# Delta rule: four steps at a time with keys and values transformed beforehand, against two steps at a time

## The chip, the cores and the metric

The kernel runs on one core of one Trainium2 chip. The metric is the device time of one execution in microseconds (us). Engines are called PE (TensorE, matmul), DVE (VectorE), ACT (ScalarE), POOL (GpSimd) and SP (SyncE, which here only issues DMAs).

## What is computed

The program is a chain of layers on 16 sequences of 256 tokens with 128 channels: a sparse mixture of experts, attention, the same sparse mixture again, a dense mixture, the delta-rule layer, and the dense mixture again. The change is in the delta-rule layer alone. Its core, cut to what matters:

```python
def step(S, inp):                      # S: [batch, 16 heads, 8, 8], starts at zero
    qt, kt, vt, at, bt = inp           # kt, qt of length 1; at, bt sigmoid gates per head
    Sk = jnp.einsum('bhde,bhe->bhd', S, kt)
    S_new = at * S - at * bt * Sk[..., :, None] * kt[..., None, :] + bt * vt[..., :, None] * kt[..., None, :]
    ot = jnp.einsum('bhd,bhde->bhe', qt, S_new)
    return (S_new, ot)
_, O = jax.lax.scan(step, S0, (q, k, v, a, bgate))     # 256 steps, one after the other
return O @ Wo.T + bo
```

## The kernel before

A prologue (projections, a short convolution, norms, gates) leaves keys, values, queries and gates in SBUF with one partition for each pair of a sequence and an index of 0 to 7: 128 partitions, each with two heads (index g, 2 values). A state is 2 x 8 x 8 = 128 numbers per partition (names g, d, e). Then comes the scan over 256 steps, and at its end a round of DMAs that turns the output from heads to channels, a projection by TensorE, and an addition to x.

The scan before, in `delta_vector`, goes two steps at a time (`block_steps`, lines 1551 to 1604). A pair is 12 DVE instructions, two of each kind because the heads are done apart so that one can wait for the instruction before the last: products of the state with two transformed keys (line 1582), their sums, which are u (1585), the second u corrected by the first (1588), outer products of u with the keys into a PSUM bank (1593), and the two new states (1598, four instructions). 16 steps are called a half (HB); POOL works by halves (`delta_gpsimd`): `gather` and `weigh` make the next-but-one half's tables, and `halves` forms query times state for 16 steps (line 1670, 2048 elements per partition) and adds the products in three further instructions (1676 twice, 1683). ACT copies two key tables per half into PSUM (1457, 1458). TensorE does nothing in the scan. The order is written out by hand with semaphores; `Fori` loops repeat a block of 32 steps 7 times after the first. A DMA round in three stretches of the time axis (`STRETCHES`, 0 to 128, 128 to 224, 224 to 256) moves the output as it gets ready (lines 1323 and 1326), and `delta_tensor` adds the bias (1395, 1399) and projects (1403) in two slices.

The kernel's instructions that a sentence can't name are printed here, with the line numbers of the profile.

## Time and profile before

| what | us |
|---|---|
| median of 3 runs | 1864.97 (1864.25 to 1870.04) |
| the profiled execution, its own time | 1867.9 |
| its span, first to last instruction | 1866.1 |
| DVE busy | 1241.7 (67%) |
| PE busy | 1245.4 (67%) |
| POOL busy | 844.6 (45%) |
| ACT busy | 714.8 (38%) |

The profiled execution's own time is 1.8 us above its span and 2.9 us above the median. Busy shares are means over layers with different limits; the stretch of the scan has to be looked at by itself. In the rows further down, a group of instructions reads: line, engine, operation, output <- inputs, shapes, count | busy us in total, mean ns of one | idle time of the engine just before them and what ended it. Tile names: `s_m_memory` holds keys, values and states, `s_scratch` and `s_prod` are working space, `bank` is PSUM, `s_qS` the products of query and state.

### The profile page before, as it was taken

To read this page: it belongs to the slowest core of one execution; us is meant where nothing else is said; L and a number is where in the kernel's file an instruction comes from. 1 tells how busy PE (TensorE), PEld (TensorE's weight loads), DVE (VectorE), ACT (ScalarE), POOL (GpSimd) and SP (SyncE) were. 2 spreads that over 40 slices of the span, in tenths; PEclk is the share of its full clock that TensorE was granted. 3 is DMA by queue.
4 is the path that set the end of the run, shared out by engine and by line. 5 is a ranking of instruction groups with operands and counts; after the bars stand their busy time and mean duration, and the time that the engine had idled before them with its cause. 6 is when DMAs were issued, how large, how long until landed. Compare 5 with 4: busy or idle time off the path is not lost.

```text
span 1866.1 us, 23784 instructions
## 1 busy us (share of the span) xinstructions
PE 1245.4 (67%) x6177; PEld 929.4 (50%) x6177; DVE 1241.7 (67%) x4089; ACT 714.8 (38%) x1476; POOL 844.6 (45%) x843
## 2 busy tenths in 40 slices
PE   4049769999999957957889998910001000599998
PEld 3048637776676646845667764400001000377776
DVE  7325466667776653536788766579999988466765
ACT  2137534444444425735565644500000000256564
POOL 3755580322231124555777550045555555165554
PEclk9999968999898978978999998955555555599999
DMA  9123210000000002320000004910001001000000
GB/s 339 48 70 104 82 36 4 21 18 18 15 24 12 12 15 82 103 70 18 20 19 16 1 1 92 182 19 1 1 1 46 1 1 35 11 7 6 11 11 12
DMA packets 85250, 73.98 MB, mean 40 GB/s; under 512 B 18111, under 2 KB 78915, under 8 KB 83588
## 3 DMA queue, kind: packets, MB, share of 16 engines
q1 hardware_dynamic: 76068, 55.59, 11.5%
q0 software_dynamic: 8192, 16.79, 3.1%
q8 instruction: 44, 0.72, 0.2%
q14 instruction: 82, 0.67, 0.1%
q10 hardware_dynamic: 864, 0.20, 0.1%
HBM read 37.43 MB, written 35.13 MB: 39 GB/s over the span
## 4 chain that ended last, share of the span: by engine, by line
PE 60%; DVE 21%; issue 9%; POOL 5%; DMA 3%; ACT 2%; DVEq 0%; ACTq 0%; SPq 0%; POOLq 0%
PE bank L645 7%; PE bank L646 7%; PE bank L647 7%; PE bank L918 5%; PE bank L945 5%; DVE s_m_memory L1598 5%; POOL slots_in L1888 4%; PE bank L2078 3%; PE bank L2080 3%; PE bank L2079 3%; PE bank L929 3%; DVE s_scratch L1585 2%; DVE s_scratch L1588 2%; DVE bank L1593 2%; PE bank L1369 2%
## 5 line engine op out<-in xcount | busy, mean ns | idle before, releaser
L359 POOL TENSOR_TENSOR s_h_low<-s_hf,s_h_high 128x512 fp32r<-128x512 f32 (+1 forms) x288 | 353.0, 1230 | 300.8 <-ACT s_h_high L355 300.1
L1888 POOL DMA_INDIRECT slots_in<-s_queries,s_to_slot x128 | 127.8, 999 | 365.8 <-DVE s_to_slot L1838 329.5
L583 ACT ACTIVATE s_ga<-bank 128x512 f32<-128x512 f32 x192 | 114.7, 597 | 189.2 <-PE bank L647 187.2
L355 ACT CAST s_h_high<-s_hf 128x512 fp32r<-128x512 f32 (+1 forms) x288 | 169.9, 590 | 28.7 <-DVE s_hf L1999 19.1
L1041 ACT ACTIVATE s_scratch<-bank,s_negm 128x128 f32<-128x128 f32 (+1 forms) x320 | 108.4, 408 | 161.6 <-DVE s_negm L1127 160.9
L645 PE MATMUL bank<-s_x_high,s_m_high 128*128 128x512 f32 x384 | 159.5, 415 | 0.0
L646 PE MATMUL bank<-s_x_low,s_m_high 128*128 128x512 f32 x384 | 155.2, 404 | 0.0
L647 PE MATMUL bank<-s_x_high,s_m_low 128*128 128x512 f32 x384 | 154.6, 403 | 0.0
L1403 PE MATMUL bank<-s_wo,s_scratch 128*128 128x128 f32 x64 | 13.4, 404 | 206.5 <-DMA s_scratch<-by_channel_o 206.5
L918 PE MATMUL bank<-s_scratch 128*128 128x512 f32 x224 | 133.3, 679 | 0.9 <-ACT s_scratch L1022 0.9
L1670 POOL TENSOR_TENSOR s_qS<-s_m_memory,s_scratch 128x2048 f32<-128x2048 f32 x16 | 64.9, 4056 | 149.9 <-DVE s_m_memory L1598 149.9
L1457 ACT COPY bank<-s_k_half 128x256 f32<-128x256 f32 x16 | 6.0, 376 | 322.4 <-POOL s_scratch L1660 322.4
L1403 PEld LDWEIGHTS bank<-s_wo,s_scratch 128*128 128x128 f32 x64 | 13.0, 314 | 209.6 <-DMA s_scratch<-by_channel_o 208.1
L1127 DVE TENSOR_REDUCE s_negm<-bank 128x2 f32<-128x512 f32 (+1 forms) x112 | 77.1, 688 | 58.3 <-PE bank L921 57.7
L1399 PE MATMUL bank<-s_bo,s_ones 1*128 1x512 f32 x8 | 7.2, 1076 | 156.8 <-DMA s_scratch<-by_channel_o 156.8
L945 PEld LDWEIGHTS bank<-s_Vx,s_scratch 128*128 128x128 f32 x896 | 110.6, 194 | 0.6
L945 PE MATMUL bank<-s_Vx,s_scratch 128*128 128x9 f32 x896 | 109.6, 250 | 0.0
L1900 POOL DMA_INDIRECT s_qS<-slots_out,s_of_slot x96 | 91.5, 953 | 38.6 <-issue 24.6
L1598 DVE SCALAR_TENSOR_TENSOR s_m_memory<-s_m_memory,s_scratch,bank 128x64 f32<-128x64 f32 x512 | 108.6, 269 | 0.4 <-DVE s_m_memory L1598 0.2
L645 PE MATMUL bank<-s_h_high,s_m_high 128*128 128x512 f32 x192 | 101.1, 527 | 3.2 <-POOL s_h_low L359 3.2
L507 DVE TENSOR_TENSOR s_hf<-s_ga,bank 128x512 f32<-128x512 f32 x64 | 43.9, 687 | 88.6 <-PE bank L647 69.2
L507 DVE TENSOR_TENSOR s_hf<-s_gg,bank 128x512 f32<-128x512 f32 x128 | 88.0, 687 | 22.1 <-PE bank L647 15.4
(292 smaller groups left out, 3499.0 us busy)
## 6 DMA issues: line engine op xcount, KB each, us to landing
s_qS<-slots_in SPq DMA_DIRECT2D x32, 256.0 KB, 3.1
slots_out<-s_ab_s SPq DMA_DIRECT2D x32, 256.0 KB, 2.4
slots_in<-s_hf SPq DMA_DIRECT2D x5, 1024.0 KB, 11.1
s_m_weights<-m_weights SPq DMA_DIRECT2D x3, 1024.0 KB, 13.6
s_m_weights<-m_weights SPq DMA_DIRECT2D x1, 2304.0 KB
s_x<-x SPq DMA_DIRECT2D x4, 512.0 KB, 10.7
slots_in<-s_queries,s_to_slot POOLq DMA_INDIRECT x128
s_qS<-slots_in SPq DMA_DIRECT2D x16, 128.0 KB, 2.3
```

The lines of the kernel that those rows point to most:

```text
L355: return copy(high, whole)
L359: return eng.tensor_tensor(low, whole, high.bitcast(F32), ALU.subtract)
L507: nc.vector.tensor_tensor(hf[:, j % NH, :], factor[:, j % 2, :], B[j % 2][:], ALU.mult).then_inc(q.h_ready, 1)
L583: nc.scalar.activation(ga[:, j % 2, :], A[j % 2][:], mix.func).then_inc(q.ga_ready, 1)
L645: pe.matmul(out, mix.high[:, k, j, :], high, start=start, stop=False)
L646: pe.matmul(out, mix.high[:, k, j, :], low, start=False, stop=False)
L647: return pe.matmul(out, mix.low[:, k, j, :], high, start=False, stop=stop)
L918: pe.matmul(S3, qa, ka, start=True, stop=False)
L945: ins = pe.matmul(Oh[:, tile, 4 * g + r0 + i, :], PTs[:, u % 2, c * P:(c + 1) * P], Vx[:, ktile + k, 4 * g + r0 + i, :], start=(k == 0), s ...
L1041: ins = nc.scalar.activation(Pr[:, u % 2, seg], SC[u % 2][:, seg], ACT.Exp, bias=negm[:, u % 2, i:i + 1])
L1598: linked(nc.vector.scalar_tensor_tensor(out=state(j + k)[:, g], in0=state(j + k - 1)[:, g], scalar=a_half[:, half, g, t + k:t + k + 1], in ...
L1888: nc.gpsimd.indirect_dma_start(slots_in, bass.IndirectOffsetOnAxis(to_slot[:, t, k:k + 1], 0), xn_ring[:, m, t % TPC, :], None).then_inc(q ...
```

## The change

The scan goes four steps (a portion, 64 of them) at a time. The coefficients of the triangle between the steps of a portion are solved beforehand: POOL multiplies pairs of keys (`pair_products`), TensorE sums them over the 8 elements by matmuls with the identity (`sum_pairs`), DVE weighs the sums (`pair_coefs`), POOL inverts the small triangle (`invert`) and multiplies keys and values by it (`kv_products`), and TensorE sums these products into two PSUM banks, W and U (`sum_kv`). ACT copies U, negated, as the ninth element beside the products (`fill_slots`). A portion is then four DVE instructions (`step`): products of the state with four W (line 1731, 512 elements), sums over nine, which are u (1734, 576 elements to 64), outer products of u with weighed keys (1744, 512), and the sum over five of these outer products and the decayed old state (1748, 640 elements to 128). ACT makes the decayed state (`decay_state`, two instructions). The heads are done together.

Outputs: POOL multiplies queries by the states at the starts of the portions (`output_products`, 2048 elements a half) and queries by u, TensorE sums both (`sum_qS`, `sum_qu`), DVE weighs (`out_coefs`), POOL multiplies by keys (`key_products`), TensorE adds these (`sum_ck`), ACT takes the output out of PSUM (`take_output`). All loops of the scan are written out. The third head-to-channel DMA stretch now waits for the second to have landed, and each output column is taken one half-index later (`+ 1`). The bias matmuls of both slices stand ahead of the wait for the DMAs, and behind the wait for the last output. Waits and semaphores in the prologue are merged, with the same order of work.

```diff
-SB = 32
-HB = SB // 2
+HB = 16
+HALVES = T // HB
+CS = 4
+CPH = HB // CS
+STEPS = T // CS
...
-        outer = bank[7][:, 0:4 * DH * DH].rearrange("p (g t d e) -> p g t d e", g=2, t=2, d=DH)
-        keys_of = [[bank[6 - half][:, w * 2 * DH * HB:(w + 1) * 2 * DH * HB].rearrange("p (g e t) -> p g e t", g=2, e=DH) for w in range(2)] for half in range(2)]
...
+        BLOCKS = ((0, 3), (12, 2), (20, 1))
+        PER = 24
...
+        WU = [bank[k][:].rearrange("p (t w g e) -> p t w g e", w=2, g=2, e=DH) for k in range(2)]
+        keys = bank[2][:].rearrange("p (h t g e) -> p h t g e", h=2, g=2, e=DH)
...
-                sp.wait_ge(q.o_taken, end_t // HB)
+                sp.wait_ge(q.o_taken, end_t // HB + 1)
+                wait_for(sp, q.o_moved, 32 * k)
...
+            def sum_kv(h):
+                pe.wait_ge(q.kv_ready, h + 1)
+                wait_for(pe, q.u_ready, CPH * (h - 1))
+                wait_for(pe, q.slots_ready, h - 1)
+                for w in range(2):
+                    rows = WU[h % 2][:, :, w].rearrange("p t g e -> p g e t")
+                    pe.matmul(rows, ident[:], kv_in[:, :, w], start=(w == 0), stop=False)
+                for w in range(2):
+                    rows = WU[h % 2][:, :, w].rearrange("p (c t) g e -> p (g e) c t", t=CS)
+                    for l, (_, n) in enumerate(BLOCKS):
+                        ins = pe.matmul(rows[:, :, :, CS - n:CS], ident[:], kv_prods[l][:, :, w].rearrange("p g e c t -> p g (e c t)"), start=False, stop=(w == 1 and n == 1))
+                ins.then_inc(q.wu_ready, 1)
...
+                for d in range(DH):
+                    ins = pe.matmul(O_of[h % 2].rearrange("p c t x -> p c (t x)"), ident[:], qS_of[:, :, d].rearrange("p c t g e -> p c (t g e)"),
+                                    start=(d == 0), stop=False)
...
+            for h in range(HALVES + 2):
+                if h + 1 < HALVES:
+                    sum_kv(h + 1)
+                if h % 2 == 0 and h + 2 < HALVES:
+                    sum_pairs(h // 2 + 1)
+                if 1 <= h <= HALVES:
+                    sum_qS(h - 1)
+                    sum_qu(h - 1)
+                if h >= 2:
+                    sum_ck(h - 2)
...
+            pe.wait_ge(q.o_taken, HALVES + 1)
             for k in range(SLICES):
-                if k == 0:
-                    for m in range(4):
-                        pe.matmul(bank[m][:], ones[0:1, :], bo[:], start=True, stop=False)
-                pe.wait_ge(q.o_loaded, 16 if k == 0 else 16 * len(STRETCHES))
-                if k:
-                    for m in range(4):
-                        pe.matmul(bank[4 + m][:], ones[0:1, :], bo[:], start=True, stop=False)
+                for m in range(4):
+                    pe.matmul(bank[4 * k + m][:], ones[0:1, :], bo[:], start=True, stop=False)
+                pe.wait_ge(q.o_moved, 32 if k == 0 else 32 * len(STRETCHES))
...
+            def decay_state(c):
+                act.wait_ge(q.state_ready, c + 1)
+                for g in range(2):
+                    ins = nc.scalar.activation(terms[:, CS, :, g], states[:, c % RING, :, g], ACT.Identity, scale=decay[:, g, c, CS - 1:CS])
+                ins.then_inc(q.decayed, 1)
...
+            for h in range(HALVES):
+                for c in range(CPH):
+                    decay_state(h * CPH + c)
+                    if c == 0 and h >= 1:
+                        turn_u(h - 1)
+                    if c == 1 and h >= 3:
+                        take_output(h - 3)
+                if h + 1 < HALVES:
+                    fill_slots(h + 1)
...
-                    for g in range(2):
-                        after(2)
-                        keys = keys_of[half][0][:, g, :, pair].rearrange("p e (t o) -> p t o e", o=1).broadcast_to([P, 2, DH, DH])
-                        over_t = before[:, g].rearrange("p (o d) e -> p o d e", o=1).broadcast_to([P, 2, DH, DH])
-                        linked(nc.vector.tensor_tensor(prods[half][:, pair, g, :, 0:DH], over_t, keys, ALU.mult))
-                    for g in range(2):
-                        after(2)
-                        linked(nc.vector.tensor_reduce(u_s[:, g], prods[half][:, pair, g], AX.X, ALU.add))
-                    for g in range(2):
-                        after(2)
-                        linked(nc.vector.scalar_tensor_tensor(out=u_s[:, g, 1], in0=u_s[:, g, 0], scalar=kk_half[:, half, g, t // 2:t // 2 + 1],
-                                                              in1=u_s[:, g, 1], op0=ALU.mult, op1=ALU.subtract))
-                    for g in range(2):
-                        after(2)
-                        keys = keys_of[half][1][:, g, :, pair].rearrange("p e (t o) -> p t o e", o=1).broadcast_to([P, 2, DH, DH])
-                        linked(nc.vector.tensor_tensor(outer[:, g], u_s[:, g].rearrange("p t (d o) -> p t d o", o=1).broadcast_to([P, 2, DH, DH]),
-                                                       keys, ALU.mult))
-                    for k, op in enumerate((ALU.subtract, ALU.add)):
-                        for g in range(2):
-                            after(2)
-                            linked(nc.vector.scalar_tensor_tensor(out=state(j + k)[:, g], in0=state(j + k - 1)[:, g],
-                                                                  scalar=a_half[:, half, g, t + k:t + k + 1], in1=outer[:, g, k],
-                                                                  op0=ALU.mult, op1=op))
...
+            def out_coefs(h):
+                v.wait_ge(q.qu_summed, h + 1)
+                wait_for(v, q.ck_ready, h)
+                nc.vector.tensor_tensor(cc_s, qu_sums, out_coef[:, :, h], ALU.mult).then_inc(q.cc_ready, 1)
...
+            def step(h, c):
+                k = h * CPH + c
+                at = slice(c * CS, (c + 1) * CS)
+                u = u_s[:, h % 2, at]
+                if c == 0:
+                    v.wait_ge(q.slots_ready, h + 1)
+                v.wait_ge(q.state_ready, k + 1)
+                over_t = spread(states[:, k % RING], 1, CS)
+                over_d = spread(WU[h % 2][:, at, 0], 2, DH)
+                links.link(v, nc.vector.tensor_tensor(prods[h % 2][:, at, :, :, 0:DH], over_t, over_d, ALU.mult))
+                if c == 0:
+                    wait_for(v, q.u_turned, h - 1)
+                nc.vector.tensor_reduce(u, prods[h % 2][:, at], AX.X, ALU.add).then_inc(q.u_ready, 1)
+                if c == 0 and 2 <= h:
+                    out_coefs(h - 2)
+                if c == 1 and h + 1 < HALVES:
+                    weigh_keys(h + 1)
+                if c == 2 and h % 2 == 0 and h + 2 < HALVES:
+                    pair_coefs(h // 2 + 1)
+                v.wait_ge(q.u_ready, k + 1)
+                over_e = spread(u, 4, DH)
+                keys_d = spread(keys[:, h % 2, at], 2, DH)
+                links.link(v, nc.vector.tensor_tensor(terms[:, 0:CS], over_e, keys_d, ALU.mult))
+                if k + 1 >= RING:
+                    v.wait_ge(q.qS_ready, (k + 1 - RING) // CPH + 1)
+                v.wait_ge(q.decayed, k + 1)
+                nc.vector.tensor_reduce(states[:, (k + 1) % RING].rearrange("p d g e -> p (d g e)"), terms.rearrange("p s d g e -> p (d g e) s"), AX.X, ALU.add) \
+                    .then_inc(q.state_ready, 1)
...
+            def invert(i):
...
+            def kv_products(h):
+                if h == 0:
+                    g_.wait_ge(q.setup, 2 + 4)
+                wait_for(g_, q.wu_ready, h)
+                at = slice(h * HB, (h + 1) * HB)
+                links.link(g_, nc.gpsimd.tensor_tensor(kv_in.rearrange("p g w e t -> p w g e t"), kv_rows[:, :, :, :, at], spread(kv_coef[:, :, :, at], 3, DH), ALU.mult))
+                kv = kv_in.rearrange("p g w e (c t) -> p g (w e) c t", t=CS)
+                inverse = (block_of(0), inv2, inv3)
+                for l, (_, n) in enumerate(BLOCKS):
+                    over = spread(inverse[l][:, :, h % 2], 2, 2 * DH)
+                    ins = nc.gpsimd.tensor_tensor(kv_prods[l].rearrange("p g w e c t -> p g (w e) c t"), over, kv[:, :, :, :, 0:n], ALU.mult)
+                ins.then_inc(q.kv_ready, 1)
...
+            def output_products(h):
...
+                g_.wait_ge(q.state_ready, (h + 1) * CPH)
+                slot = h * CPH % RING
+                nc.gpsimd.tensor_tensor(qS_of.rearrange("p c d t g e -> p (c d) t (g e)").rearrange("p x t (g e) -> p x t g e", g=2),
+                                        spread(q_half.rearrange("p c d t g -> p (c d) t g"), 4, DH),
+                                        spread(states[:, slot:slot + CPH].rearrange("p c d g e -> p (c d) g e"), 2, CS), ALU.mult).then_inc(q.qS_ready, 1)
+                g_.wait_ge(q.u_turned, h + 1)
+                qs = q_rows[:, :, h * HB:(h + 1) * HB].rearrange("p x (c t) -> p x c t", t=CS)
+                us = u_rows.rearrange("p g d (c t) -> p (g d) c t", t=CS)
+                for l, (b, n) in enumerate(BLOCKS):
+                    ins = nc.gpsimd.tensor_tensor(qu_prods[:, :, b:b + CPH * n].rearrange("p x (c t) -> p x c t", t=n),
+                                                  qs[:, :, :, l:CS - 1], us[:, :, :, 0:n], ALU.mult)
+                ins.then_inc(q.qu_ready, 1)
...
+            def key_products(h):
+                g_.wait_ge(q.cc_ready, h + 1)
+                wait_for(g_, q.o_ready, h)
...
+            for h in range(HALVES + 2):
+                if h + 1 < HALVES:
+                    if h % 2:
+                        invert(h // 2 + 1)
+                    kv_products(h + 1)
+                if h == 0:
+                    output_tables()
+                if h % 2 == 0 and h + 2 < HALVES:
+                    pair_products(h // 2 + 1)
+                if 1 <= h <= HALVES:
+                    output_products(h - 1)
+                if h >= 2:
+                    key_products(h - 2)
...```

On DVE the order of the scan, before: one pair of steps, which repeats 128 times.

```order
L1582 TENSOR_TENSOR s_scratch<-s_m_memory,bank 128x2x8x8 x2
L1585 TENSOR_REDUCE s_scratch<-s_scratch 128x16 x2
L1588 SCALAR_TENSOR_TENSOR s_scratch<-s_scratch 128x8 x2
L1593 TENSOR_TENSOR bank<-s_scratch,bank 128x128 x2
L1598 SCALAR_TENSOR_TENSOR s_m_memory<-s_m_memory,s_scratch,bank 128x64 x4
```

And with the change: the first two portions of a half and the beginning of the third.

```order
L1731 TENSOR_TENSOR s_scratch<-s_m_memory,bank 128x64x8
L1734 TENSOR_REDUCE s_scratch<-s_scratch 128x64
L1710 TENSOR_TENSOR s_kab_half<-bank,s_qS 128x48
L1744 TENSOR_TENSOR s_scratch<-s_scratch,bank 128x512
L1748 TENSOR_REDUCE s_m_memory<-s_scratch 128x128
L1731 TENSOR_TENSOR s_scratch<-s_m_memory,bank 128x64x8
L1734 TENSOR_REDUCE s_scratch<-s_scratch 128x64
L1702 TENSOR_TENSOR bank<-s_m_memory,bank 128x16x16
L1744 TENSOR_TENSOR s_scratch<-s_scratch,bank 128x512
L1748 TENSOR_REDUCE s_m_memory<-s_scratch 128x128
```

Twelve instructions for two steps have become four for four steps; the weighing of output coefficients (1710), of the next half's keys (1702) and, every other half, of pair sums stands between the second and the third of a portion.

On POOL, before: one half in the steady state, from the products of query and state to the next tables.

```order
L1670 TENSOR_TENSOR s_qS<-s_m_memory,s_scratch 128x2048
L1676 TENSOR_TENSOR s_scratch<-s_qS 128x1024
L1676 TENSOR_TENSOR s_qS<-s_scratch 128x512
L1683 TENSOR_TENSOR s_scratch<-s_qS 128x256
L1642 COPY s_k_half<-s_m_memory 128x256
L1643 COPY s_scratch<-s_queries 128x256
L1646 TENSOR_TENSOR s_scratch<-s_k_half 128x64 x2
L1650 TENSOR_TENSOR s_scratch<-s_scratch 128x64
L1650 TENSOR_TENSOR s_scratch<-s_scratch 128x32
L1650 TENSOR_TENSOR s_scratch<-s_scratch 128x16
```

And with the change, for one half (every other half has the six small instructions of `invert` ahead of it, or three of `pair_products` in the middle).

```order
L1808 TENSOR_TENSOR s_m_memory<-s_m_memory,s_scratch 128x2x2x128
L1813 TENSOR_TENSOR s_scratch<-s_kab_half,s_m_memory 128x384
L1813 TENSOR_TENSOR s_scratch<-s_kab_half,s_m_memory 128x256
L1813 TENSOR_TENSOR s_scratch<-s_kab_half,s_m_memory 128x128
L1826 TENSOR_TENSOR s_k_half<-s_queries,s_qS 128x8x4x4 x2
L1832 TENSOR_TENSOR s_m_memory<-s_k_half,s_m_memory 128x2048
L1839 TENSOR_TENSOR s_scratch<-s_queries,s_scratch 128x16x12
L1839 TENSOR_TENSOR s_scratch<-s_queries,s_scratch 128x16x8
L1839 TENSOR_TENSOR s_scratch<-s_queries,s_scratch 128x16x4
L1850 TENSOR_TENSOR s_scratch<-s_kab_half,s_m_memory 128x16x12
```

The three additions behind the 2048 products are gone from POOL (TensorE does them); products of keys and values with the triangle (1808, 1813) and of queries and keys with u (1839, 1850) have come.

## Rows read from the trace of the kernel before

**Rows 1.** Busy time by stretch: fill of the scan, scan, its tail.

```profile
1224.50:1229.80 5.30, 4.40 (x6) 1.26 (x4) 0.00 (x0) 0.68 (x2) 4.86 (x16) 0.50 0.00 0
1229.80:1582.10 352.30, 6.66 (x32) 6.46 (x32) 334.52 (x1551) 10.20 (x30) 191.12 (x253) 0.50 0.04 11
1582.10:1612.70 30.60, 13.81 (x40) 8.99 (x40) 9.30 (x33) 0.00 (x0) 8.69 (x4) 0.51 0.12 17
```

Columns: stretch and its length in us; busy us (and instructions) of PE, PE's weight loads, DVE, ACT, POOL; granted TensorE clock as a share of 2.4 GHz; DMA share; GB/s.

**Rows 2.** Chain that ended last, in order of time: start us, us, what.

```profile
1248.95 3.54 DVE s_scratch L1588 x2
...
1260.99 0.40 DVE s_prod L1582 x2
...
1263.24 0.40 DVE s_prod L1582 x2
...
1271.28 3.20 issue
```

**Rows 3.** Groups of DVE instructions in the scan.

```profile
L1588 DVE SCALAR_TENSOR_TENSOR s_scratch<-s_scratch 128x8 f32<-128x8 f32 x256 | 84.2, 366 | 0.3
...
L1585 DVE TENSOR_REDUCE s_scratch<-s_scratch 128x16 f32<-128x144 f32 x128 | 32.5, 289 | 0.0
...
L1582 DVE TENSOR_TENSOR s_scratch<-s_m_memory,bank 128x128 f32<-128x128 f32 x128 | 30.3, 275 | 24.7 <-issue 17.0 <-ACT bank L1458 7.7
```

**Rows 4.** Groups of DVE instructions elsewhere that are nearest to the new ones.

```profile
L1623 DVE TENSOR_TENSOR s_x<-s_x,bank 128x512 f32<-128x512 f32 x8 | 5.4, 679 | 12.2 <-PE bank L1403 12.2
...
L1841 DVE TENSOR_REDUCE s_picked_sum<-s_picked_b 128x8 f32<-128x32 bf16 x8 | 1.6, 198 | 0.0
...
L1802 DVE TENSOR_REDUCE s_ts_m<-s_ab 128x4 f32<-128x32 f32 x8 | 1.5, 186 | 0.3
...
L1841 DVE TENSOR_REDUCE s_picked_sum<-s_picked_b 128x8 f32<-128x64 bf16 x4 | 1.0, 254 | 0.0
...
L1802 DVE TENSOR_REDUCE s_ts_m<-s_ab 128x8 f32<-128x64 f32 x4 | 0.9, 220 | 0.2
```

**Rows 5.** Instructions in order of time, two DVE instructions of which one waits for the other.

```profile
1219.13 0.68 DVE L1531 SCALAR_TENSOR_TENSOR s_ab_s<-s_ab_s,bank 128x512 f32<-128x512 f32 x1
1219.84 0.69 DVE L1533 TENSOR_TENSOR s_ab<-s_ab_s 128x512 f32<-128x512 f32 x1
```

**Rows 6.** Groups of POOL and ACT instructions in the scan.

```profile
L1670 POOL TENSOR_TENSOR s_qS<-s_m_memory,s_scratch 128x2048 f32<-128x2048 f32 x16 | 64.9, 4056 | 149.9 <-DVE s_m_memory L1598 149.9
...
L1676 POOL TENSOR_TENSOR s_qS<-s_scratch 128x512 f32<-128x512 f32 x16 | 20.4, 1275 | 1.3
L1683 POOL TENSOR_TENSOR s_scratch<-s_qS 128x256 f32<-128x256 f32 x16 | 16.7, 1045 | 1.7 <-POOL s_qS L1676 1.0
...
L1660 POOL TENSOR_TENSOR s_scratch<-s_scratch,s_ab_odd 128x16 f32<-128x16 f32 x16 | 3.6, 222 | 0.0
...
L1457 ACT COPY bank<-s_k_half 128x256 f32<-128x256 f32 x16 | 6.0, 376 | 322.4 <-POOL s_scratch L1660 322.4
```

**Rows 7.** The chain once more, one-column matmuls in the prologue, and the tail.

```profile
1140.32 1.81 PE bank L1354 x16
...
1591.65 3.19 DMA by_channel_o<-s_m_memory
1594.86 3.93 DMA s_scratch<-by_channel_o
1598.83 7.19 PE bank L1399 x8
1606.02 6.63 PE bank L1403 x32
```

**Rows 8.** Busy time by stretch: a stretch of the prologue.

```profile
1133.00:1190.00 57.00, 57.00 (x218) 29.38 (x217) 40.65 (x81) 30.50 (x54) 0.00 (x0) 1.00 0.82 159
```

**Rows 9.** DMA issues: tile, queue, count, KB, us to landing.

```profile
by_channel_o<-s_m_memory SPq DMA_DIRECT2D x1, 768.0 KB, 4.4
s_scratch<-by_channel_o SPq DMA_DIRECT2D x1, 768.0 KB, 4.6
```

407 lines of the change are left out of this document (243 added, 164 removed).

## Prediction

> **What bounds the kernel now.** I read the busy time by stretch first, to find the scan's limit; then the chain of waits inside the scan; then the groups by line for prices. The stretch table shows the scan as 352.3 us in which DVE is busy for 334.5, POOL for 191.1, and PE, at a granted clock of 0.50 (the lower level, 1.2 GHz), for 6.7 [rows 1]. DVE is the limit, and by its own serial chain: each pair of steps needs the state of the last. In the chain a pair that nothing disturbs begins at 1260.99 and the next at 1263.24, so 2.25 us [rows 2]. 128 pairs make 288 us. The other 64 us are stalls. Once a half, 15 times after the first, the chain has a piece of about 3 us at the instruction of line 1588, seen once as 3.54 us of busy time and once as 3.20 us of "issue" [rows 2]; it comes when POOL begins its 2048 products of 4.06 us [rows 6]. That line has 8 elements and still a mean of 366 ns, above the 289 of a sum over 144 [rows 3]; of the five kinds it alone reads two tensors from SBUF, the others have a PSUM operand or one input. 15 times 3 is 45 us, shorter stalls of the same kind and the loop's turns (17.0 us of "issue" [rows 3], which partly coincide) are the rest. Ahead of the scan lie 5.3 us of fill, behind it 30.6 us until the projection ends [rows 1]. Together the part that changes takes 388.2 us. The profiled execution has its own time of 1867.9, the sum is made against it; the median of the runs is 2.9 us lower.
>
> **DVE, the path.** All 12 instructions of a pair go, and 4 come per portion of four steps. None of the four reads two tensors from SBUF, so the stalls at line 1588 go, at no price. Products of 512 elements with a PSUM operand: the nearest row is 0.679 us [rows 4], twice a portion. The sum over nine reads 576 neighbouring elements. A sum over 8 takes 186 ns for 32 elements and 220 for 64, so 1.06 ns an element, and 289 for 144 agrees [rows 3, 4]: 0.14 + 576 x 1.04 ns = 0.74 us. The sum over five (line 1748) reads 640 elements whose neighbours in the sum lie 512 bytes apart. No row has that distance. The bounds are 0.81 us, if it goes as neighbouring elements do, and for the upper end the sum of line 1841, which adds over tokens and so steps by 16 bytes: 198 ns for 32 elements and 254 for 64, 1.75 ns an element [rows 4], so 0.14 + 640 x 1.75 ns = 1.26 us. I take 1.26, as that row is the only one that adds across a stride. Each of the four waits for the one before: 0.03 us between the end of one such instruction and the next's start [rows 5], 0.14 for four. A portion is 0.68 + 0.74 + 0.68 + 1.26 + 0.14 = 3.50 us, a half of four portions 14.0. In the gap between the second and third instruction stand also one weighing of keys (256 elements, some 0.35 us of extra time), one of 48 elements (0.12) and every other half one of 192: 0.5 us. **So DVE needs 14.5 us a half against 22.0 (352.3 / 16) before, 232 us for 16 halves.**
>
> **POOL.** 16 elements take 0.222 us and 2048 take 4.056 [rows 6], so 0.19 us an instruction and 1.89 ns an element. A half has 4800 elements in 17.5 instructions (kv_in 512, triangle products 768, queries 256, query times state 2048, query times u 384, keys 384, half of the pair products 384, half of the inversion 64): 9.1 + 3.3 = 12.4 us. Of these, 1920 elements are in instructions whose innermost run is 3, 2 or 1 elements of 4. The row for scattered reads is line 1683, 1.045 us for 256 elements, 3.34 ns each [rows 6]; at that price the half takes 1920 x 1.45 ns = 2.8 us more, 15.2. I take 13.1, a quarter of the way, since two thirds of these elements still have a neighbour beside them. That is hidden behind DVE's 14.5; the cover is gone at the upper end. The Trainium skill, GPSIMD Engine Reference, Elementwise side-by-side, gives 4497 ns for a 2048-element two-input operation, where this trace has 4056; by the page's figure POOL's half would be an estimated 1 us longer, still under DVE's. The measured row decides.
>
> **PE and ACT, so far idle.** An fp32 matmul is two records; 8 records of 512 columns take 7.19 us at the lower clock [rows 7], so 3.5 ns a column, half of that at 2.4 GHz. A half has 4096 columns (sum_kv 1280, query-state 2048, keys 384, pairs 384) and eight matmuls of 48 columns that the floor of 0.12 us a record bounds (16 records of one column in 1.81 [rows 7]): 14.3 + 1.9 = 16.2 us at 1.2 GHz, some 9.4 at 2.4. At the lower level PE would never rest, and a PE that was busy all of 57 us held the upper one [rows 8]. So I expect the clock to rise, fall back in places, and PE to stay hidden. Bounds: 9.4 (hidden) and 16.2 (PE is the limit). ACT makes 8 small copies and four larger ones of some 0.38 [rows 6] a half, under 4 us; the decayed state needs about 0.5 us and is wanted 2.1 us after the state, so it costs nothing unless ACT is held up in `turn_u`, which waits for POOL; then DVE is late by as much.
>
> **The fill grows.** Before, POOL's tables and ACT's copies took 5.3 us [rows 1]. Now in series: pair products 768 elements 2.0, 8 matmuls of 96 columns at 1.2 GHz 2.7, DVE's coefficients 0.35, six small inversions 1.4, keys and values 3.2, sum_kv 1280 columns 4.4, ACT's copy 0.4, seven hand-overs 0.5: **15.0 us**.
>
> **The tail.** Before: POOL's four instructions and DVE's copy 9.6, store 3.19, load 3.93, bias 7.19, projection 6.63 [rows 7], 30.6 in all. Now POOL's last 2048 products end 0.6 us behind DVE, query times u 1.3, PE's sums 3.5 to 7.1 for the states ahead of 1.9 for u, DVE 0.2, keys 1.3, PE 0.7, ACT 0.4: the last output is taken after 10 to 15 us. The second stretch's output now comes only in the tail too, since output lags by three halves on ACT; its store and load of 4.4 and 4.6 [rows 9] stand ahead of the last store and load of 7.1. Bias matmuls run meanwhile; the projection of 3.3 to 6.6 ends it. That is 27 us with everything at 2.4 GHz, 38 at 1.2; I take 34.
>
> **The sum.** 15 + 232 + 34 = 281 against 388: 107 us less. 1867.9 - 107 = 1760.9, and 2.9 less for the median: **1758 us**.
>
> **The rivals.** *The sum over five is cheap* (0.81 us): a portion is 3.05, a half 12.7, and POOL with its waits sets some 13.3: 213 us in place of 232, **1739**. For it: the sums over neighbours; against it: line 1841. *POOL becomes the limit*: its short runs cost what line 1683's scattered reads do or more; 15.2 us a half makes 243 and 1.4 more fill, **1770**, and at 5 ns an element for these runs 18.4 a half, **1820**. For it: POOL is within two us of DVE already; against: its 8-element runs cost nothing extra in line 1670. *PE stays at 1.2 GHz*: 16.2 us a half, 259, with the longest tail, **1789**. For it: PE's clock has been at the lower level all through the scan; against: its work would be without a gap. *Slower than before*: sum_kv writes PSUM columns 32 elements apart; no matmul of this trace does. If such a write takes a multiple of its time, PE is the limit. The point from which it decides is 21.2 us a half (232 + 107 = 339 over 16): at the lower clock sum_kv of 4.4 us at 2.2 times its price, at the upper one of 2.2 us at 6.4 times. At four times and the lower clock a half is 29.4 us, 470 in all, **1997**. For it no row; against it only that nothing shows it. The Trainium skill, PSUM, Specifications, says that any non-contiguous pattern slows matmuls significantly, without a factor; no run here shows it. *The change doesn't do what it says* would be a chain that circles through all four engines for each portion: I find only ACT in a portion's circle, the others work a half or more ahead or behind, so this has next to no chance.
>
> **How the numbers follow.** Chances: forecast 0.52 (1748 to 1770), cheap sum 0.22, POOL 0.14, PE's clock 0.07, slower 0.03, no change 0.02. The likeliest gives 1758. The range takes in the cheap sum with the shorter tail (1728) and PE's clock and most of POOL's case with dearer runs (1808); what is left out is 0.1 to 0.2. A difference under 0.3% (5.6 us) is what a measurement of this kernel can't tell from none: faster 0.95, same 0.02, slower 0.03.
>
> **What would show it.** Right: in the stretch of the scan a period of 14 to 15 us a half, DVE busy nearly throughout; line 1748 at 1.26 us, 1734 at 0.74, 1731 and 1744 at 0.68; no piece of 3 us while POOL multiplies 2048; POOL busy about 13 us a half; PE's clock mostly above 0.50; 15 us from POOL's first instruction to the first of line 1731. Wrong: DVE waiting for the summed query-u products, W and U or pair sums (POOL or PE is the limit; which one is seen by who is busy), line 1748 far from 1.26, or records of the sum_kv matmuls much longer than 0.43 us per 256 columns at 2.4 GHz.

## The result and the profile after

Measured: **1763.59 us**, median of four runs (1759.28 to 1767.83), against 1866.82 before in the same comparison: ratio 0.9447, interval 0.9425 to 0.9468. Forecast were 1758 us, 1728 to 1808. The profiled execution took 1763.9 us, where the sum had said 1760.9.

Busy time by stretch of the changed kernel, for fill, scan and tail; columns as in [rows 1]:

```profile
1222.29:1238.98 16.69, 8.44 (x32) 7.70 (x32) 2.23 (x9) 1.60 (x6) 7.22 (x14) 0.53 0.00 1
1238.98:1472.20 233.22, 169.00 (x916) 152.89 (x916) 221.76 (x293) 57.60 (x173) 181.74 (x266) 0.86 0.04 10
1472.20:1508.29 36.09, 32.85 (x140) 24.42 (x140) 9.25 (x33) 1.00 (x3) 7.11 (x12) 0.72 0.26 59
```

The scan fell from 352.3 to 233.2 us, the fill grew from 5.3 to 16.7, the tail from 30.6 to 36.1: 286.0 in place of 388.2, 102.2 less. The load that opens the fill landed 2.2 us earlier (1222.3 against 1224.5), and behind the projection nothing changed (253.8 against 253.4). DVE is busy for 221.8 of 233.2 us; PE, before busy for 6.7 us of the scan, for 169.0, at a mean granted clock of 0.86.

The groups of DVE instructions in that scan, to be read beside [rows 3, 4] (busy us, mean ns, idle before):

```profile
L1748 DVE TENSOR_REDUCE s_m_memory<-s_scratch 128x128 f32<-128x640 f32 x64 | 81.0, 1265 | 2.2
L1744 DVE TENSOR_TENSOR s_scratch<-s_scratch,bank 128x512 f32<-128x512 f32 x64 | 43.8, 684 | 1.0
L1734 DVE TENSOR_REDUCE s_scratch<-s_prod 128x64 f32<-128x576 f32 x32 | 24.1, 753 | 1.1
...
L1731 DVE TENSOR_TENSOR s_scratch<-s_m_memory,bank 128x512 f32<-128x512 f32 x32 | 22.0, 688 | 10.3 <-ACT s_scratch L1569 8.8
```

The four durations are those of the forecast: 0.688, 0.753, 0.684 and 1.265 us for 0.68, 0.74, 0.68 and 1.26. DVE waits twice for any length of time: 8.8 us before the first instruction, which belong to the fill, and once inside the scan, 2.5 us for the second pair sums (line 1697), in the third portion. Two portions in order of time, one with the weighing of keys in its gap, and that wait:

```profile
1238.98 0.69 DVE L1731 TENSOR_TENSOR s_scratch<-s_m_memory,bank 128x512 f32<-128x512 f32 x1 [8.76 <-ACT s_scratch L1569]
1239.70 0.75 DVE L1734 TENSOR_REDUCE s_scratch<-s_scratch 128x64 f32<-128x576 f32 x1
1240.49 0.69 DVE L1744 TENSOR_TENSOR s_scratch<-s_scratch,bank 128x512 f32<-128x512 f32 x1
1241.21 1.26 DVE L1748 TENSOR_REDUCE s_m_memory<-s_scratch 128x128 f32<-128x640 f32 x1
1242.51 0.69 DVE L1731 TENSOR_TENSOR s_scratch<-s_m_memory,bank 128x512 f32<-128x512 f32 x1
1243.23 0.75 DVE L1734 TENSOR_REDUCE s_scratch<-s_scratch 128x64 f32<-128x576 f32 x1
1243.90 0.42 DVE L1702 TENSOR_TENSOR bank<-s_m_memory,bank 128x256 f32<-128x256 f32 x1
1244.23 0.68 DVE L1744 TENSOR_TENSOR s_scratch<-s_scratch,bank 128x512 f32<-128x512 f32 x1
...
1246.25 0.69 DVE L1731 TENSOR_TENSOR s_scratch<-s_m_memory,bank 128x512 f32<-128x512 f32 x1
...
1250.23 0.26 DVE L1697 TENSOR_TENSOR s_kab_half<-bank,s_qS 128x96 f32<-128x96 f32 x1 [2.51 <-PE bank L1441]
```

The first portion takes 3.53 us (1238.98 to 1242.51), the second 3.74 (to 1246.25). 233.2 us over 16 halves are 14.6 us a half, and without the one wait 14.4; the forecast had 14.5.

### The profile page after: what moved, and what is told of

It is laid out like the page before. It is cut to its first block, busy times and chain, and to the rows that moved or that the text cites. A ratio compares the mean times of both kernels' runs of the same rounds, so it can differ in the third digit from the quotient of the medians.

```text
span 1762.1 us, 23233 instructions
## 1 busy us (share of the span) xinstructions
PE 1425.2 (81%) x7122; PEld 1096.5 (62%) x7185; DVE 1133.4 (64%) x2843; ACT 765.0 (43%) x1625; POOL 834.5 (47%) x861
## 3 DMA queue, kind: packets, MB, share of 16 engines
q1 hardware_dynamic: 76068, 55.59, 12.2%
## 4 chain that ended last, share of the span: by engine, by line
PE 63%; DVE 18%; POOL 7%; issue 6%; DMA 3%; ACT 2%; another core or an unknown queue 1%; ACTq 0%; SPq 0%; POOLq 0%; DVEq 0%
PE bank L656 8%; PE bank L657 7%; PE bank L658 7%; PE bank L929 5%; PE bank L956 4%; POOL slots_in L2080 4%; DVE s_m_memory L1748 4%; PE bank L2270 3%; PE bank L2272 3%; PE bank L2271 3%; PE bank L940 3%; DVE s_scratch L1744 2%; PE bank L1413 2%; DVE s_scratch L1734 1%; PE bank L1388 1%
## 5 line engine op out<-in xcount | busy, mean ns | idle before, releaser
L1576 ACT ACTIVATE s_scratch<-s_m_memory,s_scratch 128x64 f32<-128x64 f32 x128 | 37.5, 340 | 173.7 <-DVE s_m_memory L1748 173.7
L2092 POOL DMA_INDIRECT s_qS<-slots_out,s_of_slot x96 | 91.4, 952 | 38.6 <-issue 24.7
L483 DVE TENSOR_TENSOR s_gg<-s_ga,bank 128x512 f32<-128x512 f32 x128 | 87.3, 682 | 22.5 <-ACT s_ga L594 17.6
L1463 PE MATMUL bank<-s_m_memory,s_ident 128*128 128x256 f32 x256 | 70.2, 436 | 30.0 <-ACT s_m_memory L1585 24.8
L1145 DVE COPY s_scratch<-bank 128x512 f32<-128x512 f32 x112 | 76.5, 683 | 23.7 <-PE bank L940 23.5
L2191 DVE TENSOR_TENSOR s_hf<-s_ga,bank 128x512 f32<-128x512 f32 (+1 forms) x96 | 57.4, 598 | 52.3 <-PE bank L2272 28.4
L2282 PE MATMUL bank<-s_ident,s_qS 128*128 128x128 f32 x160 | 27.1, 287 | 75.4 <-DMA s_qS<-slots_in 75.4
```

Source lines behind the costliest of these rows:

```text
L2092: nc.gpsimd.indirect_dma_start(taken(r, m)[:, j, k, :], None, slots_out, bass.IndirectOffsetOnAxis(of_slot[:, m * TPC + j, k:k + 1], 0)).t ...
```

## The experiments

What each edit leaves as it is isn't repeated; all times are medians, ratios are against the kernel before.

### Does the sum over five pay for its distance?

The forecast took 1.26 us from a row on another sum with a step. Another reading of that row, theory B below, is that 128 sums of few elements cost that wherever their elements lie. Three layouts of the terms tell them apart.

*near_runs*, 1759.91 us, 0.9422 (0.9378 to 0.9467):

```diff
-        terms = view(CS + 1, DH, 2, DH)
+        terms = view(DH, 2, DH, CS + 1)
...
-                links.link(v, nc.vector.tensor_tensor(terms[:, 0:CS], over_e, keys_d, ALU.mult))
+                links.link(v, nc.vector.tensor_tensor(terms[:, :, :, :, 0:CS], over_e.rearrange("p s d g e -> p d g e s"), keys_d.rearrange("p s d g e -> p d g e s"), ALU.mult))
```

> The five terms of a state element lie side by side; the product of line 1744 goes through them in the order state element, then step, and writes runs of four of every five elements. Theory A (the sum over five costs 1.26 us because it adds across a distance of 512 bytes): line 1748 falls to 0.81 us. If the product keeps its 0.69 us, a portion is 3.1 us and a half of DVE 12.6 in place of 14.4; POOL has 23.9 us of work in two halves, 12.0 a half, and comes close: 12.6 to 13.3 a half, the scan 202 to 213 us in place of 233, the kernel 1734 to 1744 us. Theory B (the price belongs to 128 sums of few elements, wherever their elements lie): line 1748 stays at 1.26 us, and the time is within 5 us of the change's or worse by what the product pays for its runs. If the product pays a stride's price (1.2 us), what the sum gains is lost: 1760 us.

*near_scatter*, 1760.28 us, 0.9415 (0.9376 to 0.9455): the same, with the product in its old order.

```diff
+                links.link(v, nc.vector.tensor_tensor(terms[:, :, :, :, 0:CS].rearrange("p d g e s -> p s d g e"), over_e, keys_d, ALU.mult))
```

> The same, but the product of line 1744 keeps its order (step, then state element) and so writes every fifth element, 20 bytes apart. Theory A: line 1748 at 0.81 us as in the run beside it; the product at 0.69 us if writing across a stride costs nothing, 1.0 to 1.2 us if it costs what reading across one does; then the time is 1735 to 1765 us. Theory B: line 1748 at 1.26 us, 1760 us or more.

*near_rows*, 1769.27 us in one run: terms 32 bytes apart, `view(DH, 2, CS + 1, DH)`, products in runs of eight.

> The five terms of a state element 32 bytes apart in place of 512: the product of line 1744 writes runs of 8 neighbours, the sum over five reads with a step of 32 bytes. Theory A (a sum pays for every distance but that of neighbours): line 1748 at 1.26 us, line 1744 at 0.69, the time as with the change, 1760 to 1767 us. Theory C (only far distances cost): line 1748 at 0.82 us, a portion of 3.1, the kernel 1735 to 1745 us.

Two groups of DVE in the scan (from the same 224 us of each run, so that up to four of the 64 instructions lie outside), first of near_runs, then of near_scatter, then of near_rows:

```profile
L1744 DVE TENSOR_TENSOR s_scratch<-s_scratch,bank 128x512 f32<-128x512 f32 x63 | 64.5, 1024 | 0.9
L1748 DVE TENSOR_REDUCE s_m_memory<-s_scratch 128x128 f32<-128x640 f32 x63 | 51.7, 820 | 2.2
```

```profile
L1744 DVE TENSOR_TENSOR s_scratch<-s_scratch,bank 128x512 f32<-128x512 f32 x62 | 67.0, 1081 | 0.9
L1748 DVE TENSOR_REDUCE s_m_memory<-s_scratch 128x128 f32<-128x640 f32 x62 | 50.8, 820 | 2.1
```

```profile
L1748 DVE TENSOR_REDUCE s_m_memory<-s_scratch 128x128 f32<-128x640 f32 x60 | 78.3, 1305 | 2.1
L1744 DVE TENSOR_TENSOR s_scratch<-s_scratch,bank 128x512 f32<-128x512 f32 x61 | 41.7, 684 | 0.9
```

Theory A holds, theory B falls: with neighbours the sum costs 0.820 us (forecast bound 0.81), with 32 bytes 1.305, with 512 bytes 1.265. So both steps are paid, the near one no less than the far one, and theory C falls too. But the product then pays: 1.081 us for writes 20 bytes apart, 1.024 in runs of four (there it also reads u and the keys across the steps, and the run doesn't tell which of the two it pays for). What the sum saved, 0.44 us, the product gave back to 0.34 and 0.40, and the kernel is within 4 us of the change's 1763.59, with overlapping intervals (the scans, 226.8 and 231.0 us, are 6.4 and 2.2 shorter). The Trainium skill, Vector Engine (DVE) Microarchitecture Reference, Measured stream behaviour on trn2, states such a rule: a port streams at its full rate only over runs of two or more adjacent words that start on 8 bytes. It gives 1.73 ns an element for a source that hops every element. The trace agrees: with the 140 ns an instruction of the prediction's working, (1265 - 140) / 640 = 1.76 ns, against (820 - 140) / 640 = 1.06 for neighbours.

### In PSUM the distance of writes is free

*terms_psum*, 1751.27 us, 0.9365 (0.9339 to 0.9390). The terms get a PSUM bank of their own, and the summed query-u products, whose bank it was, move beside the pair sums, with two more waits of PE that keep the two apart.

```diff
+        decayed, terms = view(CS + 1, DH, 2, DH)[:, 0], bank[4][:].rearrange("p (d g e s) -> p s d g e", s=CS, d=DH, g=2)
...
+                links.link(v, nc.vector.tensor_reduce(bank[4][:, 0:SW], terms.rearrange("p s d g e -> p (d g e) s"), AX.X, ALU.add))
...
+                nc.vector.tensor_tensor(states[:, (k + 1) % RING].rearrange(flat), decayed.rearrange(flat), bank[4][:, 0:SW], ALU.add) \
```

> The four new terms of a state element lie side by side in a PSUM bank of their own; the product of line 1744 writes them 16 bytes apart, a sum over four reads neighbours, and a new addition of 128 elements brings in the decayed state. The kernel has one VectorE instruction more a portion. Theory A (the price of a distance is one of SBUF; in PSUM the keys weighed at line 1702 are written 128 bytes apart at 0.42 us for 256 elements, no more than neighbours): product 0.69, sum 0.14 + 512 x 1.04 ns = 0.67, addition 0.28, one more hand-over 0.03: a portion of 3.25 us against 3.53 now, the scan some 17 us shorter, the kernel 1746 us. Theory B (distances cost in PSUM as in SBUF): product 1.08 us as in the run before, a portion of 3.6, the kernel 1765 us or more.

The groups of DVE instructions that answer to lines 1748 and 1744, and the new addition:

```profile
L1748 DVE TENSOR_REDUCE bank<-bank 128x128 f32<-128x512 f32 x64 | 44.7, 699 | 2.2
L1746 DVE TENSOR_TENSOR bank<-s_scratch,bank 128x512 f32<-128x512 f32 x64 | 44.3, 693 | 1.0
...
L1752 DVE TENSOR_TENSOR s_m_memory<-s_scratch,bank 128x128 f32<-128x128 f32 x64 | 18.3, 286 | 2.2
```

Writes 20 bytes apart cost 1.081 us in SBUF, writes 16 bytes apart 0.693 in PSUM. The step isn't the same in both; line 1702, the weighing of keys, shows one step in both places, 64 bytes by the layout of its output (the expectation above calls it 128). Its output lies in PSUM in the change and in SBUF in *keys_sbuf*, a run further down:

```profile
L1702 DVE TENSOR_TENSOR bank<-s_m_memory,bank x16: 419/420/428, 1229.8 to 1448.7; 128x256 f32<-128x256 f32 x16
```

```profile
L1702 DVE TENSOR_TENSOR s_ab<-s_m_memory,bank x16: 574/579/590, 1231.3 to 1489.2; 128x256 f32<-128x256 f32 x16
```

The same 256 writes take 0.420 us in PSUM and 0.579 in SBUF (shortest, median and longest duration in ns). Reads with a step in PSUM were not tried. Five instructions a portion are faster than four: the scan takes 218.6 us (1241.76 to 1460.40) in place of 233.2, 14.6 less where 17 were expected, and the kernel 12.3 less, with intervals that lie apart.

### The stalls with two SBUF inputs

The forecast let the stalls of the kernel before go because none of the four new instructions reads two tensors from SBUF. This was tested from both ends: one such input taken away before, one added after.

*before_psum*, 1859.82 us, 0.9954 (0.9934 to 0.9975), and its control *before_sbuf*, 1897.87 us, 1.0147 (1.0091 to 1.0203). Both split the sums of a pair by step; only the place of `second` differs.

```diff
+        second = bank[4][:, 0:2 * DH].rearrange("p (g d) -> p g d", g=2)
...
-                    for g in range(2):
-                        after(2)
-                        linked(nc.vector.tensor_reduce(u_s[:, g], prods[half][:, pair, g], AX.X, ALU.add))
+                    for k, u in enumerate((u_s[:, :, 0], second)):
+                        after(1 + k)
+                        linked(nc.vector.tensor_reduce(u, prods[half][:, t + k], AX.X, ALU.add))
...
-                                                              in1=u_s[:, g, 1], op0=ALU.mult, op1=ALU.subtract))
+                                                              in1=second[:, g], op0=ALU.mult, op1=ALU.subtract))
```

> The kernel before, its two sums of a pair split by step in place of by group, so that the second step's sums go to PSUM and line 1588 reads one tensor from SBUF and one from PSUM. Theory A (the stalls of 3 us come from an instruction of DVE with two SBUF inputs meeting POOL's 2048 products): no stall of over 1 us at that line, the scan 45 to 60 us shorter than that of the kernel beside it whose second sums stay in SBUF. Theory B (POOL's products hold DVE up whatever it reads, or the stalls are the scheduling of the loop): the two scans within 8 us of each other.

> The control of the run beside it: the same two sums split by step, the second step's sums in SBUF. Both theories: the stalls of 3 us at line 1588 as before, the scan 352 us or up to 20 us more, since two of the twelve instructions of a pair now wait for the one just before them.

The line that stalled, now line 1589, with its shortest, median and longest duration in ns, first of before_psum, then of before_sbuf:

```profile
L1589 DVE SCALAR_TENSOR_TENSOR s_scratch<-s_scratch,bank x256: 214/220/224, 1226.9 to 1568.9; 128x8 f32<-128x8 f32 x128
```

```profile
L1589 DVE SCALAR_TENSOR_TENSOR s_scratch<-s_scratch,s_second x256: 212/226/3251, 1225.3 to 1608.7; 128x8 f32<-128x8 f32 x128
```

The scans of the two, from the first product to the last state, columns as in [rows 1]:

```profile
1225.83:1570.28 344.45, 5.41 (x32) 5.22 (x32) 318.20 (x1551) 10.20 (x30) 190.75 (x253) 0.51 0.04 12
```

```profile
1224.28:1610.08 385.80, 5.36 (x32) 5.17 (x32) 359.42 (x1551) 10.20 (x30) 191.68 (x253) 0.51 0.04 10
```

With one input in PSUM all 256 instructions lie between 214 and 224 ns; with both in SBUF the longest takes 3251. The scans are 344.5 and 385.8 us long: 41 us, a little under the 45 to 60 expected, and all of it in that line, whose mean falls from 384 to 219 ns (256 times 165 ns are 42 us). In the kernel before the same line has a mean of 366 ns [rows 3]; against 219 that is an estimated 38 us. (The control's scan is 33 us longer than that of the kernel before, where up to 20 were expected; two more waits on the instruction just before are what its edit adds, and nothing was tried on them alone.)

*keys_sbuf*, 1805.47 us, 0.9664 (0.9645 to 0.9684), is the other end: the changed kernel with one line edited.

```diff
-        keys = bank[2][:].rearrange("p (h t g e) -> p h t g e", h=2, g=2, e=DH)
+        keys = ab[:].rearrange("p g t -> p (g t)").rearrange("p (h t g e) -> p h t g e", h=2, g=2, e=DH)
```

> The changed kernel with its weighed keys in SBUF in place of PSUM, so that the product of line 1744 reads two tensors from SBUF; nothing else differs. Theory A (an instruction of VectorE with two SBUF inputs is held up until POOL's running instruction ends): once a half it meets the 2048 products of 3.74 us and loses up to that, and it meets shorter ones of 0.4 to 1.1 us besides, since POOL is busy for 12 of 14.4 us: line 1744 has instructions of over 2 us, 2 to 4 us are lost in a half, the kernel 30 to 65 us slower than the change, 1795 to 1830 us. Theory B (the stalls of the kernel before had another reason, and the change removed them by its shorter chain): line 1744 stays at 0.69 us, the time within 5 us of the change's.

The new place is in SBUF. The product of line 1744 by duration (shortest, median, longest) and as a group; the scan; then one such product, and the POOL instruction that it met:

```profile
L1744 DVE TENSOR_TENSOR s_scratch<-s_scratch,s_ab x64: 672/971/3589, 1241.9 to 1511.4; 128x512 f32<-128x512 f32 x64
...
L1744 DVE TENSOR_TENSOR s_scratch<-s_scratch,s_ab 128x512 f32<-128x512 f32 x64 | 81.5, 1273 | 1.0
```

```profile
1240.41:1513.39 272.98, 189.11 (x916) 167.99 (x916) 260.76 (x293) 57.77 (x173) 203.05 (x266) 0.76 0.03 8
```

```profile
1314.22 1.77 DVE L1744 TENSOR_TENSOR s_scratch<-s_scratch,s_ab 128x512 f32<-128x512 f32 x1
```

```profile
1311.70 3.75 POOL L1832 TENSOR_TENSOR s_m_memory<-s_k_half,s_m_memory 128x2048 f32<-128x2048 f32 x1
```

The product begins at 1314.22 while POOL's 2048 products run until 1315.45, and ends half a microsecond behind them. Its mean rises from 684 to 1273 ns, 64 times 0.59 = 37.7 us; line 1702, which now writes to SBUF, adds 16 times 0.16 = 2.5; the scan grows by 39.8 (273.0 us). The shortest product, 672 ns, is no longer than in the change: two SBUF inputs cost nothing by themselves. The hold-up goes both ways, as POOL's busy time in the scan rises from 181.7 to 203.1 us. Theory A is shown in both kernels: the place of one operand is worth some 40 us.

### How well are POOL and TensorE hidden?

*pool_double*, 1807.70 us, 0.9681 (0.9657 to 0.9705): line 1832 issued twice. *pe_double*, 1774.33 us, 0.9502 (0.9468 to 0.9536): the matmuls of line 1463 issued twice, the first eight overwritten by the second.

```diff
-                for d in range(DH):
+                for i, d in enumerate(list(range(DH)) * 2):
...
-                                    start=(d == 0), stop=False)
+                                    start=(d == 0), stop=(i == DH - 1))
```

> The changed kernel with the 2048 products of line 1832 made twice in each half, 3.74 us more of POOL a half. Theory A (POOL is hidden behind VectorE with 2.5 us to spare a half, since it has 23.9 us of work in two halves of 28.9): its work is now 31.4 us in two halves, so a half takes 15.7 us in place of 14.4, the scan 20 us more, the tail 3.7 more: 1787 us, VectorE waiting for slots, keys or pair sums. Theory B (POOL is hidden whatever it does): only the tail's 3.7 us, 1767 us. Theory C (POOL stands in the chain of every half): 16 times 3.74 and the tail, 1825 us.

> The changed kernel with the query-state sums of line 1463 made twice, 16 records of 0.38 us more a half at 2.4 GHz. TensorE has 10.5 us of busy time a half of 14.4 at a mean granted clock of 0.87. Theory A (TensorE is hidden with some 4 us to spare, and its clock falls only where it rests): with 6.1 us more it is busy all the time, the clock goes to 1.0, a half takes 15.5 to 16 us, the scan 17 to 25 us more, the tail 6 more: 1787 to 1795 us. Theory B (the clock falls whatever it does): 17.2 us a half, 44 more in the scan, 1815 us. Theory C (hidden whatever it does): only the tail, 1770 us.

The scans by stretch, of pool_double, then of pe_double; then two halves in the middle of the scan, of the change, then of pool_double:

```profile
1240.20:1506.70 266.50, 184.32 (x888) 161.80 (x889) 222.72 (x292) 57.29 (x172) 235.80 (x278) 0.77 0.03 9
```

```profile
1239.59:1473.18 233.59, 203.74 (x1128) 184.77 (x1129) 222.03 (x292) 57.39 (x172) 180.25 (x263) 0.92 0.03 10
```

```profile
1325.70:1354.60 28.90, 23.42 (x124) 21.46 (x124) 27.83 (x38) 7.35 (x22) 23.89 (x36) 0.82 0.00 1
```

```profile
1307.59:1341.54 33.95, 24.82 (x125) 21.84 (x125) 27.88 (x38) 7.36 (x22) 31.33 (x37) 0.80 0.00 1
```

TensorE is hidden with more to spare than theory A of that run gave it: with 256 matmul records more, 212 of them in the scan, the scan is as long as before (233.6 us); PE's busy time rises by only 34.7 us, as its mean clock goes to 0.92. Only the tail is longer, 40.4 us for 36.1. Theory C of that run holds, at this size of addition. POOL has little to spare. Its addition costs 33 us in the scan and 9 in the tail (45.2 us), more than theory A of that run (20 and 3.7), less than theory C. Waits in the scan of pool_double (engine and line, cause, us in total, times, longest), then the sums of line 1463 in one half:

```profile
DVE s_kab_half L1710 <- PE bank L1472: 32.3, 13, 2.6
POOL s_k_half L1826 <- PE bank L1472: 20.1, 14, 5.9
...
1315.19 6.57 PE L1463 MATMUL bank<-s_m_memory,s_ident 128*128 128x256 f32 x16 [3.66 <-POOL s_m_memory L1835]
```

Now POOL sets the pace: in the two halves it is busy for 31.33 of 33.95 us, the 31.4 of theory A, the chain of waits between them lies on POOL alone, and DVE's waits for the sums over query-u (line 1472), 32.3 us, make up the scan's growth. What theory A left out are the 2.6 us in which POOL isn't busy: hand-overs, and 0.9 us a half in which POOL too waits for line 1472. Those sums stand behind the ones of line 1463, which begin when POOL's products are there and then run at the lower clock (6.57 us for 16 records, where 3.69 is usual in the change; median record 634 ns against 379, mean clock of the scan 0.77 against 0.86). So the limit behind DVE is POOL's work and, by a smaller part, a circle from POOL through PE back to POOL. That the lower clock is what closes this circle is read from these rows; no run took it away.

### The tail, and the faster version

*tail_bias*, 1757.82 us, 0.9406 (0.9387 to 0.9425):

```diff
-        STRETCHES = ((0, P), (P, T - 2 * HB), (T - 2 * HB, T))
+        STRETCHES = ((0, P), (P, T - 3 * HB), (T - 3 * HB, T))
...
+                if h == HALVES:
+                    pe.wait_ge(q.state_ready, STEPS + 1)
+                    pe.matmul(bank[0][:], ones[0:1, :], bo[:], start=True, stop=True).then_inc(q.proj_ready, 1)
...
-                for m in range(4):
-                    pe.matmul(bank[4 * k + m][:], ones[0:1, :], bo[:], start=True, stop=False)
...
+            for n in range(CHUNKS):
+                nc.vector.tensor_tensor(chunk_of(n), chunk_of(n), bank[0][:].rearrange("p (b d) -> p b d", d=D), ALU.add).then_inc(q.yT_ready, 1)
```

> Behind the scan: one bias matmul in place of eight bias rows, before the last sums of outputs, and VectorE adds it to x while it has nothing to do; the second stretch of outputs ends at step 208 in place of 224, so that it can be stored before the last outputs are there. Theory A (TensorE's bias rows, 7.0 and 3.6 us, and the late transfer of the second stretch stand on the path): the tail goes from 36.1 us to 14.5 until the last output is taken, 7.1 to store and load it, 5.4 for the projection: 27 us, the kernel 9 us shorter, 1755 us. Theory B (the tail is bound by the sums of outputs and by the lower clock alone): less than 4 us.

*both*, that and terms_psum, 1741.79 us, 0.9318 (0.9299 to 0.9337):

> The edits of the two runs beside it together. If both theories A hold, their gains add up, since one lies in the scan and one behind it: 17 + 9 = 26 us, 1738 us. If POOL's 24 us of work in two halves or TensorE's sums come to the limit at 13.3 us a half, the scan gains less and VectorE is seen waiting: 1742 to 1755 us.

The chain of waits in the tail, of the change, then of tail_bias (start us, us, what):

```profile
1486.31 0.41 ACT s_m_memory L1585
...
1486.86 6.98 PE bank L1504 x8
1493.83 5.43 PE bank L1509 x32
1499.27 3.63 PE bank L1504 x8
1502.89 5.40 PE bank L1509 x32
```

```profile
1487.42 5.10 DMA by_channel_o<-s_m_memory
...
1492.54 3.98 DMA s_m_memory<-by_channel_o
...
1496.56 5.46 PE bank L1511 x32
```

In the change everything behind the last output is PE: bias rows of 6.98 and 3.63 us and both halves of the projection, 21.4 us. Without the bias rows the last stretch's store and load set the end; the tail is 29.0 us (1473.04 to 1502.02), 7.1 less where 9 were expected, since the last store, of 384 KB now and not 256, took 5.10 us and not 3.2. The run has two edits, the bias and the shorter second stretch, and doesn't tell what each is worth. The two gains add up: *both* has the short scan (218.7) and the short tail (27.8), and 21.8 us less than the change, with intervals that lie apart.

*both_warm*, 1744.29 us, 0.9339 (0.9309 to 0.9370): 12 matmuls that nobody reads ahead of the first pair sums.

> The faster version (terms in PSUM and the other tail) with 12 matmuls of 384 columns whose results nobody reads, where TensorE rests for 13.5 us ahead of the first pair sums, waiting for the load of keys, values and queries. In the fill TensorE's three groups take 3.73 + 2.08 + 2.67 = 8.5 us at a granted clock of 0.54. Theory A (the clock of the fill is low because TensorE rested before it, and the fill waits for TensorE): the first group runs at 2.4 GHz, about 1.9 us; the others too if the rest of 5.7 us between them lets the clock stand: the kernel 2 to 4 us faster than without, 1738 to 1740 us. Theory B (the fill is bound by hand-overs and the floor of short records): less than 1 us. If the 12 matmuls run at 1.2 GHz all the way, they take 16 us and the fill starts up to 2 us late.

Three stretches of it, while the 12 run, the rest behind them, and the pair sums:

```profile
1215.60:1225.10 9.50, 9.50 (x25) 5.26 (x24) 3.12 (x8) 1.15 (x2) 0.00 (x0) 0.84 0.88 97
1225.10:1229.08 3.98, 0.02 (x1) 0.00 (x0) 1.13 (x4) 0.00 (x0) 1.76 (x3) 0.98 0.01 0
1229.08:1232.90 3.82, 3.73 (x16) 3.49 (x16) 0.00 (x0) 0.00 (x0) 0.00 (x0) 0.50 0.00 0
```

The 12 matmuls raised the clock, but the load was late in this execution (it landed at 1227.2, in *both* at 1222.8), PE rested for 4.0 us behind them, and the pair sums ran at 0.50 again and took the same 3.73 us. The run doesn't decide between its theories: PE wasn't kept busy up to the work that it was meant to speed up.

## Why the prediction was right, step by step

- **DVE as the path** was right, and so were its four durations and the half of 14.5 us (measured 14.6, with one wait of 2.5 us that was not foreseen). The choice at the sum over five, 1.26 between 0.81 and 1.26, was the one that mattered: 0.45 us, 64 times, is 29 us of DVE. (The row of line 1802, which priced the sum over nine, takes a maximum and not a sum; the price held.) The layouts above show that the reason given for it, adding across a stride, was the true one.
- **"So the stalls at line 1588 go"** was right, with its reason: 41 us between the two versions of the kernel before, 40 when the stalls are put back in the new one. They were counted at 45 us and more. So of the 119 us that the scan lost, some 40 are the stalls; the rest is the shorter chain and the loop's turns.
- **The small instructions in the gap** were put at 0.35 us for the weighing; the portion that has it is 0.2 us longer (3.74 against 3.53), as 0.1 us of it lies beside the sum before and it stands where DVE waits anyway.
- **POOL's 13.1 us a half** was too much: the two halves above have 23.89, 12.0 each. Both parts of the term were mis-sized: the runs of 1 to 3 elements cost some 0.4 us a half above the price by element, where 0.7 were counted, and the 2048 products take 3.736 us where the row had 4.056. Nothing hung on it, as DVE was the limit; pool_double shows what decides when it is not.
- **PE** was right in its direction (clock up, falling back in places, hidden); busy 10.6 us a half, between the bounds of 9.4 (its terms add up to 9.1) and 16.2.
- **The rival "slower"**, a price for PSUM columns 32 elements apart, is refuted by rows of the trace after: 256 columns 32 apart (line 1451) and 256 neighbours (line 1463) have the same shortest record. The profile models the ends of matmuls, so their starts are the better evidence: the groups shown behind it give 0.24 us from start to start at line 1451 and 0.22 at line 1463.

```profile
L1451 PE MATMUL bank<-s_m_memory,s_ident x64: 379/631/797, 1233.6 to 1442.5; 128*128 128x256 f32 x64
L1463 PE MATMUL bank<-s_m_memory,s_ident x256: 379/379/796, 1260.5 to 1480.8; 128*128 128x256 f32 x128
...
1297.23 1.10 PE L1451 MATMUL bank<-s_m_memory,s_ident 128*128 128x256 f32 x4 [1.69 <-issue]
...
1303.78 3.69 PE L1463 MATMUL bank<-s_m_memory,s_ident 128*128 128x256 f32 x16 [2.15 <-ACT s_m_memory L1585]
```

Line 1451 has the higher median: it often comes first behind a wait of 3 to 6 us for POOL, and then four records take 2.07 us in place of 1.10. The Trainium skill, PSUM — Partial Sum Buffer, Specifications (TRN2), says that any non-contiguous pattern slows matmuls significantly; for these writes the measurement says otherwise.

- **The fill**, 16.7 for 15.0: the pair sums took 3.73 us where 2.7 were counted, and the six inversions 1.9 for 1.4.
- **The tail**, 36.1 for 34: the last output was taken 14.5 us behind the last state, inside the 10 to 15, but "bias matmuls run meanwhile" was wrong. They wait for the last output, as the change has them, and stand on the path with 6.98 and 3.63 us; the projection counts twice. Transfers that were counted lie beside this. The sum for the upper clock was also wrong in itself: its terms add up to 29.4 and not 27. That 34 came out near is luck: the errors nearly cancelled. tail_bias shows the true order of the waits.
- **The last 2.9 us**, taken off to come from the profiled execution to the median, were not there: the profiled execution took 1763.9, the median is 1763.6.
- **The total** owes some of its nearness to luck: fill, scan and tail came to 286.0 us where the sum had 281, and the load that landed 2.2 us earlier, which no term had, took part of that back.

## What to carry to other kernels

Price each operand's walk and place, not only its elements. In SBUF, DVE paid some 0.7 to 0.8 ns an element for a step in reading as in writing, so moving the step from the sum to the product gains little (2 to 6 us of scan); in PSUM a step in writing was free. An operand moved to PSUM also ended the stalls of an instruction with two SBUF inputs beside a busy POOL, 40 us here. And a queue of waits behind the last result is read from what the waiting engine still has to do, not from the transfers alone. Not tried: u written with its steps as neighbours, so that the product reads and writes runs in SBUF and the sum adds neighbours.

## What the runs showed of the hardware that was not expected

- Scattered writes of DVE: 512 elements, 20 bytes apart in SBUF, 1.081 us; 16 bytes apart in PSUM, 0.693; neighbours in SBUF, 0.684. 256 elements, 64 bytes apart: 0.579 in SBUF, 0.420 in PSUM.
- POOL's 2048 products take 4.056 us before and 3.736 after, with operands that are walked in another order. That DVE held POOL up before isn't the reason: in before_psum no instruction of line 1589 stalls, and the products still take 4.057 us. Which operand's order it is was not tried.
- In both_warm PE was busy for 9.5 us and rested for 4.0, with a granted clock of 0.98 in the rest; its next work ran at 0.50 from the first record.
